# A transformer layer on 8 cores: five products of each h block change engine, from GpSimd to VectorE

### Which function is being tuned?

```python
x = x + attn(layernorm(x), wq, wk, wv, wo, inv_freq)      # scores between the heads of one token
x = x + ffn(layernorm(x))
# ffn, with W = (bytes - 128) * scale of each output:
g = einsum('bsh,ih->bsi', hidden_state, Wg)     # 2048 -> 8192
u = einsum('bsh,ih->bsi', hidden_state, Wu)
h = silu(g) * u
return einsum('bsi,hi->bsh', h, Wd)             # 8192 -> 2048
```

### Which lines change?

The five operations that make `hx` slices 1, 6, 3, 4 and 5 go out of GpSimd's list and into VectorE's: slices 1 and 6 right behind the operation that makes slice 0 (p = 5), slices 3, 4 and 5 right behind the one that makes slice 2 (p = 6), for each of the two token blocks. The wait for the earlier store of `hx` is not repeated, since VectorE has it ahead of `h21` in the same unit.

```diff
--- before.py
+++ after.py
@@ -534,7 +534,7 @@
             e.tensor_tensor(x2s1[0][:], x2q[0][0][0][:], x2q[0][1][1][:],
                             ALU.add).then_inc(s_xp, 1)
             for v in range(NU):
-                _, mat, blocks = unit(v)
+                _, _, blocks = unit(v)
                 for b in blocks:
                     kb = v - 2 * b
                     e.wait_ge(s_cp[b], 4 * kb + 2)
@@ -564,18 +564,6 @@
                     e.wait_ge(s_ted, 2 * NT)
                     e.tensor_tensor(x2s1[1][:], x2q[1][0][0][:], x2q[1][1][1][:],
                                     ALU.add).then_inc(s_xp, 1)
-                for b in blocks if mat else ():
-                    ku = v // 2 - b
-                    hq = lambda i: hx[b][:, i * 512:(i + 1) * 512]
-                    if ku >= 1:
-                        e.wait_ge(s_hst[b], 16 * ku)
-                    e.wait_ge(s_h[b], 4 * ku + 3)
-                    e.tensor_tensor(hq(1), h21[b][:], hq(0), ALU.add).then_inc(s_hc[b], 1)
-                    e.tensor_tensor(hq(6), h12[b][:], hq(0), ALU.subtract).then_inc(s_hc[b], 1)
-                    e.wait_ge(s_h[b], 4 * ku + 4)
-                    e.tensor_tensor(hq(3), hq(2), h12[b][:], ALU.add).then_inc(s_hc[b], 1)
-                    e.tensor_tensor(hq(4), hq(2), hq(0), ALU.add).then_inc(s_hc[b], 1)
-                    e.tensor_tensor(hq(5), h21[b][:], hq(2), ALU.subtract).then_inc(s_hc[b], 1)
 
             for f in range(2):
                 for tt in range(8):
@@ -784,11 +772,22 @@
                             e.wait_ge(s_sg[b], 4 * ku + 3)
                             e.scalar_tensor_tensor(hq(0), m2[b][:], hi, sg[b][2][:],
                                                    ALU.mult, ALU.mult).then_inc(s_h[b], 1)
+                            e.wait_ge(s_h[b], 4 * ku + 3)
+                            e.tensor_tensor(hq(1), h21[b][:], hq(0),
+                                            ALU.add).then_inc(s_hc[b], 1)
+                            e.tensor_tensor(hq(6), h12[b][:], hq(0),
+                                            ALU.subtract).then_inc(s_hc[b], 1)
                         if mat and p == 6:
                             e.wait_ge(s_c11[b], kb + 1)
                             e.wait_ge(s_sg[b], 4 * ku + 4)
                             e.scalar_tensor_tensor(hq(2), m5[b][:], lo, sg[b][3][:],
                                                    ALU.mult, ALU.mult).then_inc(s_h[b], 1)
+                            e.wait_ge(s_h[b], 4 * ku + 4)
+                            e.tensor_tensor(hq(3), hq(2), h12[b][:],
+                                            ALU.add).then_inc(s_hc[b], 1)
+                            e.tensor_tensor(hq(4), hq(2), hq(0), ALU.add).then_inc(s_hc[b], 1)
+                            e.tensor_tensor(hq(5), h21[b][:], hq(2),
+                                            ALU.subtract).then_inc(s_hc[b], 1)
                     if 7 * v + p + 6 < 7 * NU:
                         make_gu(7 * v + p + 6)
                     if v == 0 and p == 6:
```

### Where does the old version spend its time?

One profiled execution on the slowest core, in us unless ns is written; L12 is line 12 of the kernel. 1 busy time (PEld: TensorE's weight loads), 2 busy tenths in 40 slices (PEclk: granted clock), 3 DMA queues, 4 the chain that ended last, 5 costly groups with the idle time before them and its releaser, 6 DMA issues.

```text
span 3597.4 us, 49168 instructions; the slowest of 8 cores (3581.2 to 3597.4 us)
## 1 busy us (share of the span) xinstructions
PE 3354.3 (93%) x16192; PEld 1542.4 (43%) x16192; DVE 1787.9 (50%) x1938; ACT 1013.4 (28%) x1862; POOL 1382.4 (38%) x951
## 2 busy tenths in 40 slices
PE   4899999999997999999999999999998899999998
PEld 2444444445553444444444444444443344444443
DVE  2300000037767766676677667666766233552255
ACT  2411111136553333233333333332333111001200
POOL 0000000000005777777777777777677101200120
PEclk9999999999998999999999999999999999999999
DMA  6555444235541234324333442343242866795565
GB/s 138 135 103 107 90 92 95 64 135 194 193 152 59 47 57 65 54 44 65 59 53 50 65 59 47 57 65 52 46 65 57 252 193 184 228 275 182 184 194 186
DMA packets 197878, 399.81 MB, mean 111 GB/s; under 512 B 45568, under 2 KB 119424, under 8 KB 191360
## 3 DMA queue, kind: packets, MB, share of 16 engines
q1 hardware_dynamic: 186112, 346.34, 39.5%
q0 software_dynamic: 9216, 33.56, 5.5%
q10 hardware_dynamic: 2304, 16.78, 1.1%
HBM read 312.74 MB, written 117.44 MB: 120 GB/s over the span
## 4 chain that ended last, share of the span: by engine, by line
PE 49%; POOL 19%; issue 15%; DVE 8%; DMA 5%; ACT 3%; DVEq 1%; ACTq 0%; POOLq 0%; SPq 0%
PE ps L1036 21%; PE ps L882 16%; PE ps L955 6%; PE ps L1008 5%; POOL m L553 4%; DMA xrow<-x_own 4%; POOL hx L578 3%; DVE wop L646 3%; POOL m L555 2%; POOL hx L576 2%; POOL hx L573 2%; POOL hx L574 2%; ACT m L1190 2%; POOL c21g L543 2%; POOL hx L577 1%
## 5 line engine op out<-in xcount | busy, mean ns | idle before, releaser
L1008 PE MATMUL ps<-x2q,wop 128*128 128x512 bf16 x4096 | 925.8, 383 | 77.7 <-ACT m L1190 76.2
L1036 PE MATMUL ps<-wdb,har 128*128 128x512 bf16 x3584 | 776.9, 380 | 14.3 <-DMA har<-a_sc 10.0
L1008 PE MATMUL ps<-x2s,wop 128*128 128x512 bf16 x3072 | 692.2, 380 | 38.3 <-DVE m L756 28.2
L1008 PEld LDWEIGHTS ps<-x2q,wop 128*128 128x128 bf16 x4096 | 402.1, 99 | 579.4 <-issue 112.9
L1036 PEld LDWEIGHTS ps<-wdb,har 128*128 128x128 bf16 x3584 | 351.0, 98 | 440.2 <-issue 19.9
L1008 PEld LDWEIGHTS ps<-x2s,wop 128*128 128x128 bf16 x3072 | 298.1, 98 | 415.1 <-issue 66.1
L882 PE MATMUL ps<-xnT,pw 128*128 128x512 bf16 x2048 | 442.2, 379 | 0.0
L1190 ACT ACTIVATE m<-ps 128x512 f32<-128x512 f32 x512 | 284.5, 598 | 546.6 <-PE ps L1008 529.6
L697 DVE TENSOR_REDUCE nmx<-ps 128x4 f32<-128x512 f32 x64 | 43.3, 677 | 584.1 <-PE ps L932 583.8
L646 DVE SCALAR_TENSOR_TENSOR wop<-gu 128x1024 bf16<-128x1024 uint8 x198 | 331.9, 1703 | 0.0
L543 POOL TENSOR_TENSOR c21g<-m,m 128x512 f32<-128x512 f32 x128 | 186.2, 1473 | 368.4 <-ACT m L1190 368.4
(11 more groups left out here) (86 smaller groups left out, 2790.6 us busy)
## 6 DMA issues: line engine op xcount, KB each, us to landing
har<-a_sc SPq DMA_DIRECT2D x224, 512.0 KB, 4.7
a_sc<-hx SPq DMA_DIRECT2D x64, 896.0 KB, 12.8
gu<-gu_t SPq DMA_DIRECT2D x66, 512.0 KB, 4.6
xrow<-x_own SPq DMA_DIRECT2D x16, 1024.0 KB
xr<-x_own SPq DMA_DIRECT2D x16, 1024.0 KB, 5.0
y_sc<-xr ACTq DMA_DIRECT2D x16, 1024.0 KB, 4.2
uq<-wd_t SPq DMA_DIRECT2D x32, 512.0 KB, 9.3
y1b<-y_sc SPq DMA_DIRECT2D x64, 256.0 KB, 6.3
```

The costliest lines, as they stand in the source:

```text
L1008: ins = e.matmul(gu_bank(kb, b, p), wop[g % 8][:, c * 128:(c + 1) * 128], x2[:, c * 512:(c + 1) * 512], start=(c == 0), stop=(c == 7))
L1036: ins = e.matmul(bank(tt), har[j % 4][:, (tt // 4) * 2048 + cc * 512 + (tt % 4) * 128: (tt // 4) * 2048 + cc * 512 + (tt % 4 + 1) * 128], ...
```

### How fast was the old version?

| what | value |
|---|---|
| time, median of 3 runs | 3601.61 us (3598.4 to 3604.28) |
| the profiled execution: time, and span of its slowest core | 3598.96 us, 3597.4 us |
| TensorE (PE) busy | 3354.3 us, 93% |
| VectorE (DVE) busy | 1787.9 us, 50% |
| GpSimd (POOL) busy | 1382.4 us, 38% |
| ScalarE (ACT) busy | 1013.4 us, 28% |
| gate/up matmuls (L1008), first and last start | 1094.4 us, 2790.2 us |
| idle of PE before gate/up matmuls on x2q, on x2s | 77.7 us, 38.3 us |

### What happened to the run time?

Faster: a run takes 3.4% less time than it did.

The changed kernel takes 3480.47 us against 3602.95 us before (medians over four executions of each on the same chip); the ratio is 0.966, with a 95% interval of 0.964 to 0.968. It is faster by 122 us. One of the four of each had a die at a lower clock; the ratio and all other comparisons and times of single executions leave such executions out, except for cores of a die that kept its clock.

The account below looks back on a forecast made before the run. The prediction held that gate/up could be bound by TensorE but stalled once each period on GpSimd; 29.3 periods at 3.4 us less each is 100 us, down gains nothing, so 3601.6 less 100 is 3502 us, range 3485 to 3555 us.

Parts of the forecast that it names:

- That ten `hx` operations stand ahead of `c21g` in GpSimd's list: Gate/up, behind an up unit: ten hx operations, up to 2.13 us each, delay c21g; TensorE stalls 2.42 us each period.
- one link: Gate/up: VectorE idles 7.00 us for GpSimd's m, ScalarE can't overwrite m, TensorE waits 2.42 us for ScalarE.
- VectorE takes the ten on: Gate/up, VectorE: 0.35 us per operation, some 4 us a period with waits, from 35.8 to 40 of 48.6 us.
- its weight operations: Gate/up, VectorE: its weight operations should shorten where GpSimd falls silent beside them; no size given.
- The strongest way to slower: VectorE's sums beside busy GpSimd: 1.25 us each, period 53 us, kernel 3631 us; chance of slower overall 0.06.
- the saving, 3.4 us in each period: Gate/up, 1264 us to near 2790 us: 29.3 periods of 52.0 us, each 3.4 us shorter, 100 us in all.
- TensorE's own period: Gate/up, start of stage: 479 matmuls in 104 us, taken as 48.6 us for a period of 224.

### Why was the prediction right in its cause and too small in its size?

**The main cause, measured.** The kernel before lost 3.85 us in every period of 52.0 us in gate/up, in one stall of 2.42 us and smaller ones behind it, because GpSimd started `c21g` of the gate unit late, behind ten `hx` operations. ScalarE's silu waited for `c21g`, the copies of product 3 stood behind that silu, and TensorE waited for the bank that they free. The stall follows one sum in three kernels. A gate unit of 112 matmuls lasts 24.1 us at TensorE's pace of 0.215 us; TensorE goes on 4.87 us after `c21g` starts:

| kernel | `c21g` starts, us into the gate unit | TensorE goes on, us after that | idle of TensorE there |
|---|---|---|---|
| only slices 1 and 6 moved | 20.1 | 4.88 | 0.66 us |
| before | 21.9 | 4.87 | 2.42 us |
| changed, with a wait on GpSimd added | 22.9 | 4.87 | 3.41 us |
| changed | 6.4 | does not wait | none |

The start of the unit is taken as the p = 1 matmuls' start less 3.45 us (6.9 us before p = 2 for the first kernel). The idle time is the start plus 4.87 less 24.1, within 0.3 us; 0.16 us of that is the record of the last matmul, 0.379 us long where the next could start after 0.215. The added wait put no work on GpSimd and took none from VectorE, and the kernel went from 3480.5 to 3674.4 us. Lateness of `c21g` alone is enough to make the stall. The other way round, with only the five operations of token block 1 moved, half of the amount, `c21g` started 8.5 us in, TensorE did not wait for ScalarE, and that traced execution took 3479.5 us. Three others of the same kernel took 3519 to 3526 us; what held up their slower cores was not traced.

**That ten `hx` operations stand ahead of `c21g` in GpSimd's list: right as the cause, wrong in one link.** The prediction had VectorE idle for 7.00 us for GpSimd's `m`, ScalarE unable to overwrite `m`, and so TensorE waiting for ScalarE. What ScalarE waited for was `c21g` itself:

```profile
1887.32 0.72 ACT L1199 ACTIVATE sg<-c21g,gsc 128x512 f32<-128x512 f32 x1 [11.91 <-POOL c21g L543]
...
1890.12 1.06 ACT L1190 ACTIVATE m<-ps 128x512 f32<-128x512 f32 x2
```

TensorE went on at 1890.84 us, behind the first of these two copies. In the code the copies of product 3 wait for VectorE's last sum of the unit before, not for the sum that waited 7.00 us. GpSimd's late `m`, by way of VectorE, shows only in the smaller stall of 0.75 us behind (the one that ends at 1845.09 us, a period earlier). The forecast did not depend on the link, since both ways begin at GpSimd's late sums.

That the place in the list counts shows in another run. With GpSimd keeping all ten operations but behind the next unit's sums, TensorE's wait for ScalarE was gone. That kernel was slower all the same, 3744 us, because the `hx` store then came late and VectorE waited 468.3 us for it; only two cores of another execution, not traced, took 3475.0 and 3494.2 us. So in GpSimd's list the `hx` operations would have to stand early for the store and yet behind `c21g`. With VectorE making the sums there is no such choice, but the store is not far behind: on cores 0 and 4 of the changed kernel VectorE waited 215.1 and 192.8 us for it, which TensorE did not feel.

**"VectorE takes the ten on": right, with a price off.** I estimated 0.35 us each, some 4 us a period. They took 0.42 us where GpSimd was silent, and 0.42 to 0.88 us on average, 6.1 us a period for the ten. VectorE's busy time still rose by 2.3 us a period only (944.47 us of 1376 us at 52.0 us a period is 35.7 us; 1086.84 us of 1376 at 48.15 is 38.0 us). Of the 3.8 us that came back, its weight operations (some ten in a period) gave some 1.7 us, as forecast: they fell from 1.70 to 1.56 us and from 1.95 to 1.75 us. Another 1.5 us, not forecast, came from the operations that make `h21` (from 1.67 to 1.25 us) and slices 0 and 2. GpSimd was busy beside them for less of the time, 706.91 us of 1376 against 1022.24.

The same sum of slice 4 had a median of 0.42 us in the changed kernel and of 1.37 us with GpSimd filled with scratch sums. The Trainium skill (SBUF — State Buffer, "Who interferes with whom") says that a VectorE instruction with two SBUF inputs contends with a GpSimd instruction that reads SBUF, that the ports they share are an exclusive lock, and that the order of issue decides who blocks. The traces agree that VectorE's sum is slowed; that one engine is blocked in full they do not show.

**"The strongest way to slower": did not come, and is real.** I priced it at 1.25 us for a sum and 3631 us. With GpSimd made to repeat the sums into a scratch tile, two of VectorE's five sums took 1.37 us and the kernel 3676.7 us; VectorE's own line made 109 us of TensorE's waits there, and GpSimd's late sums, by way of VectorE and ScalarE, 83 us. In the change GpSimd was busy for 51% of the stretch from 1264 to 2640 us, where it was 74% before: the move that loads VectorE also empties GpSimd.

**The step that failed: the saving, 3.4 us in each period and nothing more at the end of the stage.** The sum was 29.3 periods at 3.4 us, 100 us. I took 48.6 us as TensorE's own period from a stretch of the kernel before that looked free, 479 matmuls in 104 us, with 103.46 us busy. It was not quite free: after, 484 fall into 104 us, and the period is 48.15 us. That is 3.85 us saved, not 3.4: over 29.3 periods 113 us, which would give 3489 us, still inside the range. The rest, 7 to 8 us, is 1 us at the start of the stage and otherwise its end, which I had counted as ordinary periods. The last two units have one token block only, 56 matmuls each, while the same ten `hx` operations stood ahead of `c21g`, so the stall there was 8.87 us:

```profile
2772.77 1.25 POOL L543 TENSOR_TENSOR c21g<-m,m 128x512 f32<-128x512 f32 x1
...
2776.41 3.16 PE L1008 MATMUL ps<-x2q,wop 128*128 128x512 bf16 x8 [8.87 <-ACT m L1190]
```

In the kernel after TensorE does not wait for ScalarE there either. With both, the last gate/up matmul comes 120.6 us earlier, and the time is 3480.5 us, 4.5 us below the range.

**What the clock added: nothing that shows.** TensorE's granted clock mostly alternates between 1.00 and 0.98 over stretches of 104 us in the kernel before and is 1.00 from 1160 to 2616 us after. From 1892 to 1896 us of the kernel before, behind such a stall, it was 0.63 with 14 matmuls, where 20 or 21 are usual: about three quarters of those 4 us at 1.2 GHz and not at 2.4. TensorE had been idle for 2.42 us just before. But the stalls that end at 1838.78, 1890.84 and 1942.88 us are 52.06 and 52.04 us apart, the first period without a half-clock stretch and the second with it. Where the clock was halved, the smaller stall of 0.75 us was missing and the next stall was shorter, 1.84 us. That fits a period that the chain over GpSimd's list sets, and not TensorE's pace.

### What carries over to other kernels?

An engine that is busy 74% of a stretch can still set its time: look for the operation in its list that others wait for, and then at what stands ahead of it. The gain of moving work is what it takes off that stretch up to the next limit, not its share of the busy time; two of five slices took 2.2 us off and brought 2.0 us a period, and half of the operations, those that stood last in front of `c21g`, brought all of it in the traced execution (3479.5 us; three others took 3519 to 3526 us). A stall that is counted by periods can be much longer in the short units at the end of a stage: 8.87 us here, against 2.42 us. Before an operation is put later, see which buffer its result frees, since a late store with one buffer stalls the writer of the next turn. And take an engine's own pace from a stretch whose busy share is full, not nearly full.

### What did the runs show of the hardware that was not expected?

The stall of 3.41 us in each period, made by an added wait of GpSimd for TensorE in the changed kernel, cost more than it lasted: the granted clock fell to 0.94 on average from 1264 to 2640 us and the period rose by 6.5 us. The stalls of 2.42 us of the kernel before went with a mean of 0.99, and there the half-clock stretches added nothing to the period.

The landing of the same 896 KB store varied from kernel to kernel and core to core, with medians from 7.3 us (kernel before, core 4) to 19.3 us (slices 3 to 5 moved, core 3). Three of the kernels (slices 3 to 5 moved, block 1 moved, order changed) ended some cores of one execution between 3459 and 3496 us and others at 3514 us or later. In the two traces of late cores, those of slices 3 to 5 moved and of the order changed, VectorE waits for that store, 301 to 469 us in all. In the changed kernel it waits up to 215.1 us for it and TensorE stays busy. What sets the landing time was not tried.
